# The SBUF tiles of odd length are allocated last, so the tiles behind them move to multiples of 128 bytes

## The chip, the cores and the metric

The kernel runs on one core of a Trainium2 chip. The metric is device time in microseconds of that core. Three runs of the kernel before lie between 255.43 and 256.14 us.

## What is computed

The reference is one gated cross-attention block with top-k, followed by a gated feed-forward network (FFN), both with a residual, on x of shape 4 x 1024 x 256 and a context of 4 x 154 x 256, all in float32:

```python
def _read(query, mem_state, top_k, Wq, bq, Wk, bk, Wv, bv, Wo, bo):
    q = query @ Wq.T + bq
    k = mem_state @ Wk.T + bk
    v = mem_state @ Wv.T + bv
    scores = jnp.einsum('btd,bsd->bts', q, k) * scale
    vals, idx = jax.lax.top_k(scores, top_k)             # top_k is 32
    scores = masked.at[b_ix, t_ix, idx].set(vals)        # the rest is -inf
    attn = jax.nn.softmax(scores, axis=-1)
    return jnp.einsum('bts,bsd->btd', attn, v) @ Wo.T + bo
...
h = jax.nn.relu(jnp.einsum('bsh,hi->bsi', hidden_states, W1) + b1)   # W1 256 x 1024
return jnp.einsum('bsi,ih->bsh', h, W2) + b2
...
x = x + jnp.tanh(g_xattn[0]) * xattn(_layernorm(x), ctx_1024, 32, ...)
x = x + jnp.tanh(g_ffn[0]) * ffn(_layernorm(x), ...)
```

## The kernel before

The 4096 tokens are cut into eight groups of 512 (four tiles of 128 rows). The folded weights (key with query, value with output) are made once. Then for each group: `scores` multiplies tokens and keys, VectorE finds the 32 largest of each row (`topk_round`, `pick`), `transpose_picked` turns the picked weights, `attend` multiplies them with the folded values, VectorE adds the residual, GpSimd normalises, `transpose_x2n` turns the result, and the FFN follows for two tiles (256 tokens) at a time.

A product that must be near float32 precision is made of three matmuls in the type `float32r`, with each operand split in a rounded part ("hi") and a rest ("lo"): hi by hi, hi by lo, lo by hi. In `ffn_in(u, c)` the weights `w1_hi`/`w1_lo` are the stationary operand (128 columns, loaded by an LDWEIGHTS ahead of each matmul) and the tokens `x2nt_hi`/`x2nt_lo` the moving one (256 columns); it has six matmuls, on lines 418 to 420. In `ffn_out(u, c)` the hidden values `hid_hi`/`hid_lo` are stationary and `w2_hi`/`w2_lo` moving; it has six too, on lines 430, 431 (in `hid_hi_products`) and 435 (in `hid_lo_product`). There are 16 units u of eight chunks c, so 768 matmuls of `ffn_in` and 768 of `ffn_out`. `attend(a, p)` is built alike: `pt_hi`/`pt_lo` stationary, `vals_hi`, `vals_lo` and `vals_rest` moving, eight matmuls with 256 columns (lines 384 to 387), 128 in all. The scores (line 345) and transposes (lines 366 and 400) are in plain float32; a float32 product shows as two records in the profile, a transpose as one.

The order of instructions on each engine is written out by hand at the end of each engine's block; semaphores tie the engines together. Nothing in it depends on where tiles lie.

Where a tile lies in a partition of SBUF is set by the order of the `sb(...)` calls alone: each tile begins at the end of the one before, rounded up to 32 bytes. The first one of the kernel begins at byte 16512, a multiple of 128. A tile whose length is not a multiple of 128 bytes (for instance `ctx_in`, 4928 bytes, or `bk_bq`, 8 bytes) shifts all behind it. All strides inside the FFN's tiles are multiples of 512 bytes, so the slices that TensorE takes begin where the tile does, modulo 128. These starts, from the sizes in the code, are as follows for the kernel before (bytes, and the remainder by 128):

```
w1_hi 132480 (0)     w1_lo 140672 (0)     x2nt_hi 203328 and 207424 (64)   x2nt_lo 211520 and 215616 (64)
hid_hi 51616 (32)    hid_lo 59808 (32)    w2_hi 148864 (0)                 w2_lo 157056 (0)
pt_hi 187776 (0)     pt_lo 189824 (0)     vals_hi 117120 (0)               vals_lo 121216 (0), vals_rest 125312 (0)
xt_in 167520, 171616 (96)   keys 99872 (32)   picked 183648 (96)   x2n 199232 (64)   ident 98784 (96)
```

Of the kernel before, what the change touches and what calls it, by code (L numbers as in the profile page):

```python
# [4 lines left out]
B, T, S, D, F = 4, 1024, 154, 256, 1024  # L5
P = 128
TILES = 4
GROUP = TILES * P
GROUPS = B * T // GROUP
PER_BATCH = T // GROUP  # L10
KD = D // P
KF = F // P
# [16 lines left out]
def gated_block(nc, x, x_t, w_kq, ctx_t, w_vo, small, w1, w2, out):  # L29
    f32, f32r = mybir.dt.float32, mybir.dt.float32r  # L30
# [3 lines left out]
    with stack:  # L34
        def sb(name, shape, dt=f32):
            return stack.enter_context(nc.sbuf_tensor(name, shape, dt))
# [4 lines left out]
        def sem(name):  # L41
            return stack.enter_context(nc.semaphore(name))

        wkq_in = sb("wkq_in", [P, KD, 2 * (D + 1)])
        wk_in, wq_in = wkq_in[:, :, 0:D + 1], wkq_in[:, :, D + 1:2 * (D + 1)]
        ctx_in = sb("ctx_in", [P, KD, B * S])
        wvo_in = sb("wvo_in", [P, KD, 2 * D + 1])
        bk_bq = sb("bk_bq", [P, KD])
        mt = sb("mt", [P, KD, D])
        key_bias = sb("key_bias", [P, KD + 1])  # L50

        ctx_u = sb("ctx_u", [P, KD, B * S])
        wo_bv = sb("wo_bv", [P, KD, D])
        neg_mean = sb("neg_mean", [P, 1])
        ones_row = sb("ones_row", [1, P], f32r)
        vo_bias_hi = sb("vo_bias_hi", [P, D], f32r)
        vo_bias_lo = sb("vo_bias_lo", [P, D], f32r)
# [7 lines left out]
        w1_in = sb("w1_in", [P, KD, F])  # L65
        w2_in = sb("w2_in", [P, KF, D])
        x_ring = sb("x_ring", [P, X_RING, TILES * D])
        small_in = sb("small_in", [P, 2 + KF + 2 * D])
        wk, bk = wk_in[:, :, 0:D], wk_in[:, :, D:D + 1]
        wq, bq = wq_in[:, :, 0:D], wq_in[:, :, D:D + 1]  # L70
        wv, wo_t, bv = wvo_in[:, :, 0:D], wvo_in[:, :, D:2 * D], wvo_in[:, :, 2 * D:2 * D + 1]
        b1 = small_in[:, 2:2 + KF]
        bo = small_in[:, 2 + KF:2 + KF + D]
        b2 = small_in[:, 2 + KF + D:2 + KF + 2 * D]

        ident = sb("ident", [P, P])
        ones = sb("ones", [P, P])
        neg_half = sb("neg_half", [P, TILES])

        tanh_g = sb("tanh_g", [P, 2])  # L80
        keys = sb("keys", [P, KD, B * S])
        score_bias = sb("score_bias", [P, B * S])
        mt_stats = sb("mt_stats", [P, KD, 6])
        mt_mean = sb("mt_mean", [P, KD, 2])
        u_col = sb("u_col", [P, KD])
        rest_row = sb("rest_row", [1, P])
        wvo = sb("wvo", [P, KD, D])
        vo_bias = sb("vo_bias", [P, D])

# [9 lines left out]
        w2_lo = sb("w2_lo", [P, KF, D], f32r)  # L99
        b2_pair = sb("b2_pair", [P, 2, D])  # L100

        stats1 = sb("stats1", [P, TILES, 6])
        mv1 = [sb(f"mv1_{i}", [P, TILES, 2]) for i in range(2)]
        norm1 = [sb(f"norm1_{i}", [P, 2, TILES]) for i in range(2)]
        xt_in = [sb(f"xt_in_{i}", [P, KD, GROUP]) for i in range(2)]
        score = sb("score", [P, TILES, S])
        top = sb("top", [P, TILES, TOPK])
        neg_max = sb("neg_max", [P, TILES])
        left = sb("left", [P, TILES, S])
        probs = sb("probs", [P, TILES, S])  # L110
        picked = sb("picked", [P, TILES, 2 * P])
        inv_denom = sb("inv_denom", [P, TILES])
        pt_hi = sb("pt_hi", [P, 2, 2 * P], f32r)
        pt_lo = sb("pt_lo", [P, 2 * P], f32r)


        x2 = [sb(f"x2_{i}", [P, TILES, D]) for i in range(2)]
        stats2 = sb("stats2", [P, TILES, 6])
        mv2 = sb("mv2", [P, TILES, 2])
        norm2 = sb("norm2", [P, 3, TILES])  # L120
        x2n = sb("x2n", [P, TILES, D])
        x2nt_hi = [sb(f"x2nt_hi_{i}", [P, KD, GROUP], f32r) for i in range(2)]
        x2nt_lo = [sb(f"x2nt_lo_{i}", [P, KD, GROUP], f32r) for i in range(2)]

        z_ps = [bank("z_ps0"), bank("z_ps1")]
        y_ps = [bank("y_ps0"), bank("y_ps1")]
# [1286 lines left out]
```

## Time and profile before

| | us |
|---|---|
| time, median of 3 runs | 255.83 (255.43 to 256.14) |
| profiled execution: span from first to last instruction | 254.5 |
| busy: TensorE matmul / weight load | 249.7 / 242.8 |
| busy: VectorE / GpSimd / ScalarE | 177.6 / 171.4 / 152.4 |

The profiled execution's own time is given by its span of 254.5 us; what lies around the span (launch and end) is not in the profile, and the median of the timed runs is 1.3 us above the span. Matmuls overlap in the pipeline, so the time that one costs is read from start to start, not from its duration.

### The profile page before, as it was taken

The page shows a single profiled execution, that of the slowest core. Times are in us where ns is not written, and L with a number is a line of the kernel's source. Part 1 is how long each engine was busy: PE and PEld are TensorE (multiplying, and loading weights), DVE is VectorE, ACT ScalarE, POOL GpSimd, SP SyncE. Part 2 cuts the span into 40 slices and gives each one's busy share as a digit, 9 for nine tenths or more (in the row PEclk, how much of TensorE's full clock was granted, in tenths as well). Part 3 has the DMA queues.
Part 4 walks back from the last instruction along what each step waited for, and adds up shares of the span by engine and source line. Part 5 has one row for each costly group of instructions (what it writes and reads, how often), then busy time and mean ns, then how long its engine had stood idle before and what let it go on. Part 6 is the DMA issues. An engine that isn't in the chain of part 4 may idle for free.

```text
span 254.5 us, 6003 instructions
## 1 busy us (share of the span) xinstructions
PE 249.7 (98%) x2014; PEld 242.8 (95%) x2014; DVE 177.6 (70%) x744; ACT 152.4 (60%) x388; POOL 171.4 (67%) x264
## 2 busy tenths in 40 slices
PE   8999999999999999999999999999999999999995
PEld 7866898999999999999999999999999999999994
DVE  2798999999996398588757794679448795421042
ACT  2576677865664755575466565675566657555652
POOL 3457996897995893569636993669456964696300
PEclk9999999999999999999999999999999999999999
DMA  7992203103312210321120211001100001001011
GB/s 223 379 416 117 66 18 107 27 3 93 115 43 85 82 43 35 91 84 45 41 85 9 76 43 45 0 3 43 43 3 0 10 34 45 1 29 56 0 44 41
DMA packets 6878, 17.30 MB, mean 68 GB/s; under 512 B 800, under 2 KB 2368, under 8 KB 6592
## 3 DMA queue, kind: packets, MB, share of 16 engines
q1 hardware_dynamic: 6848, 16.93, 19.0%
q8 instruction: 16, 0.26, 0.4%
q14 instruction: 14, 0.11, 0.1%
HBM read 12.44 MB, written 4.19 MB: 65 GB/s over the span
## 4 chain that ended last, share of the span: by engine, by line
PE 90%; DVE 6%; POOL 2%; issue 1%; ACT 0%; POOLq 0%; ACTq 0%
PE y_ps L435 11%; PE y_ps L431 11%; PE z_ps L418 11%; PE z_ps L420 11%; PE y_ps L430 11%; PE z_ps L419 11%; PE sc_ps L345 6%; PE pt_ps L366 2%; PE att_ps L400 1%; PE att_ps L387 1%; DVE left L960 1%; PE att_ps L384 1%; PE att_ps L386 1%; PE y_ps L247 1%; PE att_ps L385 1%; DVE top L956 1%
## 5 line engine op out<-in xcount | busy, mean ns | idle before, releaser
L1279 POOL TENSOR_TENSOR hid_lo<-hid,hid_hi 128x256 fp32r<-128x256 f32 x120 | 87.0, 744 | 34.6 <-ACT hid L748 33.9
L747 ACT ACTIVATE hid_hi<-z_ps,small_in 128x256 fp32r<-128x256 f32 x128 | 60.6, 473 | 70.1 <-PE z_ps L420 69.8
L418 PE MATMUL z_ps<-x2nt_hi,w_hi 128*128 128x256 f32 x256 | 73.1, 285 | 0.0
L420 PE MATMUL z_ps<-x2nt_hi,w_lo 128*128 128x256 f32 x256 | 71.5, 279 | 0.0
L419 PE MATMUL z_ps<-x2nt_lo,w_hi 128*128 128x256 f32 x256 | 71.1, 278 | 0.0
L430 PE MATMUL y_ps<-w_hi,hid_hi 128*128 128x256 f32 x248 | 66.0, 288 | 0.0
L431 PE MATMUL y_ps<-w_lo,hid_hi 128*128 128x256 f32 x248 | 64.5, 282 | 0.0
L748 ACT ACTIVATE hid<-z_ps,small_in 128x256 f32<-128x256 f32 x128 | 60.4, 472 | 0.0
L435 PE MATMUL y_ps<-w_hi,hid_lo 128*128 128x256 f32 x248 | 50.4, 282 | 0.0
L418 PEld LDWEIGHTS z_ps<-x2nt_hi,w_hi 128*128 128x128 f32 x256 | 48.3, 188 | 0.0
L419 PEld LDWEIGHTS z_ps<-x2nt_lo,w_hi 128*128 128x128 f32 x256 | 48.2, 188 | 0.0
L420 PEld LDWEIGHTS z_ps<-x2nt_hi,w_lo 128*128 128x128 f32 x256 | 48.1, 188 | 0.0
L431 PEld LDWEIGHTS y_ps<-w_lo,hid_hi 128*128 128x128 f32 x248 | 46.8, 189 | 0.0
L430 PEld LDWEIGHTS y_ps<-w_hi,hid_hi 128*128 128x128 f32 x248 | 46.8, 189 | 0.1
L435 PEld LDWEIGHTS y_ps<-w_hi,hid_lo 128*128 128x128 f32 x248 | 38.4, 189 | 0.2 <-DVE hid_lo L1045 0.2
L960 DVE MATCH_REPLACE8 left<-top,left 128x154 f32<-128x154 f32 x96 | 28.4, 304 | 0.0
L956 DVE MAX8 top<-left 128x8 f32<-128x154 f32 x96 | 25.4, 306 | 0.0
L968 DVE SCALAR_TENSOR_TENSOR picked<-left,probs 128x154 f32<-128x154 f32 x32 | 16.3, 546 | 7.4 <-ACT probs L722 7.4
L1273 POOL TENSOR_TENSOR x<-x,b_pair 128x512 f32<-128x512 f32 x16 | 20.6, 1289 | 0.0
L981 DVE SCALAR_TENSOR_TENSOR x<-att_ps,inv_denom,x_ring 128x256 f32<-128x256 f32 x31 | 13.6, 480 | 8.5 <-PE att_ps L387 8.3
L345 PE MATMUL sc_ps<-keys,xt_in 128*128 128x154 f32 x128 | 19.5, 295 | 0.0
L975 DVE TENSOR_TENSOR pt_lo<-pt_ps,pt_hi 128x256 fp32r<-128x256 f32 x16 | 6.7, 420 | 17.3 <-ACT pt_hi L735 17.3
(155 smaller groups left out, 404.2 us busy)
## 6 DMA issues: line engine op xcount, KB each, us to landing
x_ring<-x SPq DMA_DIRECT2D x8, 512.0 KB, 4.5
out<-x SPq DMA_DIRECT2D x15, 256.0 KB, 2.0
xt_in<-x_t SPq DMA_DIRECT2D x7, 512.0 KB, 3.6
w_in<-w SPq DMA_DIRECT2D x2, 1024.0 KB, 10.8
wkq_in<-w_kq SPq DMA_DIRECT2D x1, 514.0 KB, 3.4
wvo_in<-w_vo SPq DMA_DIRECT2D x1, 513.0 KB, 6.6
xt_in<-x_t SPq DMA_DIRECT2D x2, 256.0 KB, 4.9
ctx_in<-ctx_t SPq DMA_DIRECT2D x1, 462.0 KB, 10.1
```

The source lines that it names most:

```text
L345: last = mm(sc_ps[p][:, t * S:(t + 1) * S], xt_in[n % 2][:, k, rows], keys[:, k, at:at + S], start=k == 0, stop=k == KD - 1)
L418: mm(dst, w1_hi[:, k, cols], hi[:, k, toks], start=k == 0, stop=False)
L419: mm(dst, w1_hi[:, k, cols], lo[:, k, toks], start=False, stop=False)
L420: last = mm(dst, w1_lo[:, k, cols], hi[:, k, toks], start=False, stop=k == KD - 1)
L430: mm(ffn_sum(u, j), hid_hi[:, c % RING, rows], w2_hi[:, c, :], start=opens, stop=False, skip_group_check=True)
L431: mm(ffn_sum(u, j), hid_hi[:, c % RING, rows], w2_lo[:, c, :], start=False, stop=False, skip_group_check=True)
L435: return mm(ffn_sum(u, j), hid_lo[:, c % RING, rows], w2_hi[:, c, :], start=False, stop=c == KF - 1, skip_group_check=True)
L747: func(hid_hi[:, c % RING, :], z_ps[c % 2][:, 0:2 * P], ACT.Relu, bias=b1[:, c:c + 1]).then_inc(hid_hi_made, 1)
L748: func(hid[:, c % RING, :], z_ps[c % 2][:, 0:2 * P], ACT.Relu, bias=b1[:, c:c + 1]).then_inc(hid_made, 1)
L956: nc.vector.max(top[:, j, 8 * r:8 * r + 8], score[:, j, :] if r == 0 else left[:, j, :]).then_inc(topk_step, 1)
L960: nc.vector.match_replace(left[:, j, :], top[:, j, 8 * r:8 * r + 8], score[:, j, :] if r == 0 else left[:, j, :], TAKEN).then_inc(topk_ste ...
L1279: nc.gpsimd.tensor_tensor(hid_lo[:, slot, :], hid[:, slot, :], hid_hi[:, slot, :], ALU.subtract).then_inc(hid_lo_made, 1)
```

## The change

Tiles whose length is not a multiple of 128 bytes, and small ones, are allocated behind all the others; the slices that are taken of them are named there too. No instruction is added, removed or moved: the rows of all five engines read the same before and after, but for line numbers, which are one higher behind line 130 or so.

```diff
-        wkq_in = sb("wkq_in", [P, KD, 2 * (D + 1)])
-        wk_in, wq_in = wkq_in[:, :, 0:D + 1], wkq_in[:, :, D + 1:2 * (D + 1)]
-        ctx_in = sb("ctx_in", [P, KD, B * S])
-        wvo_in = sb("wvo_in", [P, KD, 2 * D + 1])
-        bk_bq = sb("bk_bq", [P, KD])
         mt = sb("mt", [P, KD, D])
-        key_bias = sb("key_bias", [P, KD + 1])
-
-        ctx_u = sb("ctx_u", [P, KD, B * S])
+
         wo_bv = sb("wo_bv", [P, KD, D])
-        neg_mean = sb("neg_mean", [P, 1])
         ones_row = sb("ones_row", [1, P], f32r)
...
-        small_in = sb("small_in", [P, 2 + KF + 2 * D])
...
-        stats1 = sb("stats1", [P, TILES, 6])
-        mv1 = [sb(f"mv1_{i}", [P, TILES, 2]) for i in range(2)]
-        norm1 = [sb(f"norm1_{i}", [P, 2, TILES]) for i in range(2)]
-        xt_in = [sb(f"xt_in_{i}", [P, KD, GROUP]) for i in range(2)]
         score = sb("score", [P, TILES, S])
-        top = sb("top", [P, TILES, TOPK])
...
+        x2nt_hi = [sb(f"x2nt_hi_{i}", [P, KD, GROUP], f32r) for i in range(2)]
+        x2nt_lo = [sb(f"x2nt_lo_{i}", [P, KD, GROUP], f32r) for i in range(2)]
+
+        wkq_in = sb("wkq_in", [P, KD, 2 * (D + 1)])
+        ctx_in = sb("ctx_in", [P, KD, B * S])
+        wvo_in = sb("wvo_in", [P, KD, 2 * D + 1])
+        bk_bq = sb("bk_bq", [P, KD])
+        key_bias = sb("key_bias", [P, KD + 1])
+        ctx_u = sb("ctx_u", [P, KD, B * S])
+        neg_mean = sb("neg_mean", [P, 1])
+        small_in = sb("small_in", [P, 2 + KF + 2 * D])
...
```

The starts after the change, as above:

```
w1_hi 104064 (0)     w1_lo 112256 (0)     x2nt_hi 167040 and 171136 (0)    x2nt_lo 175232 and 179328 (0)
hid_hi 33408 (0)     hid_lo 41600 (0)     w2_hi 120448 (0)                 w2_lo 128640 (0)
pt_hi 151680 (0)     pt_lo 153728 (0)     vals_hi 88704 (0)                vals_lo 92800 (0), vals_rest 96896 (0)
xt_in 138880, 142976 (0)    keys 203808 (32)  picked 147584 (0)    x2n 162944 (0)    ident 78464 (0)
```

## Rows read from the trace of the kernel before

**Rows 1.** The page: span, busy times, granted clock in 40 slices, chain that ended last

```profile
span 254.5 us, 6003 instructions
PE 249.7 (98%) x2014; PEld 242.8 (95%) x2014; DVE 177.6 (70%) x744; ACT 152.4 (60%) x388; POOL 171.4 (67%) x264
PEclk9999999999999999999999999999999999999999
PE 90%; DVE 6%; POOL 2%; issue 1%; ACT 0%; POOLq 0%; ACTq 0%
```

**Rows 2.** Waits of TensorE: who waited for whom, us in total, times, longest

```profile
PE y_ps L247 <- DVE ones L872: 1.0, 1, 1.0
PE att_ps L400 <- POOL x2n L1265: 0.4, 1, 0.4
```

**Rows 3.** Busy time by stretch: start:end, length, then each engine's busy us

```profile
100.00:140.00 40.00, 40.00 (x344) 40.00 (x343) 28.56 (x124) 24.81 (x65) 26.25 (x43) 1.00 0.20 62
140.00:180.00 40.00, 40.00 (x344) 40.00 (x343) 30.33 (x141) 23.90 (x62) 31.04 (x47) 1.00 0.09 33
```

**Rows 4.** TensorE in order of time: start, duration; two chunks of `ffn_in`

```profile
148.34 0.28 PE L418 MATMUL z_ps<-x2nt_hi,w_hi 128*128 128x256 f32 x1
...
148.69 0.28 PE L418 MATMUL z_ps<-x2nt_hi,w_hi 128*128 128x256 f32 x1
...
149.60 0.28 PE L420 MATMUL z_ps<-x2nt_hi,w_lo 128*128 128x256 f32 x1
149.72 0.28 PE L430 MATMUL y_ps<-w_hi,hid_hi 128*128 128x256 f32 x1
```

**Rows 5.** The same view: three chunks of `ffn_out`, then two of `ffn_in`

```profile
143.40 0.28 PE L430 MATMUL y_ps<-w_hi,hid_hi 128*128 128x256 f32 x1
...
145.29 0.40 PE L435 MATMUL y_ps<-w_hi,hid_lo 128*128 128x256 f32 x2
145.53 0.29 PE L418 MATMUL z_ps<-x2nt_hi,w_hi 128*128 128x256 f32 x1
...
146.92 0.28 PE L430 MATMUL y_ps<-w_hi,hid_hi 128*128 128x256 f32 x1
```

**Rows 6.** The same view: the eight matmuls of an `attend`

```profile
130.39 0.28 PE L384 MATMUL att_ps<-vals_hi,pt_hi 128*128 128x256 f32 x1
130.51 0.28 PE L385 MATMUL att_ps<-vals_lo,pt_hi 128*128 128x256 f32 x1
130.62 0.28 PE L386 MATMUL att_ps<-vals_hi,pt_lo 128*128 128x256 f32 x1
130.74 0.28 PE L387 MATMUL att_ps<-vals_rest,pt_hi 96*128 96x256 f32 x1
130.86 0.28 PE L384 MATMUL att_ps<-vals_hi,pt_hi 128*128 128x256 f32 x1
...
131.34 0.28 PE L418 MATMUL z_ps<-x2nt_hi,w_hi 128*128 128x256 f32 x1
```

**Rows 7.** The same view: an `attend` right behind an `ffn_out`

```profile
60.27 0.28 PE L384 MATMUL att_ps<-vals_hi,pt_hi 128*128 128x256 f32 x1
...
61.23 0.29 PE L418 MATMUL z_ps<-x2nt_hi,w_hi 128*128 128x256 f32 x1
```

**Rows 8.** Chain that ended last, by piece: start us, us, what

```profile
151.99 1.05 PE sc_ps L345 x8
```

**Rows 9.** Groups of ScalarE: busy us, mean ns, idle before

```profile
L735 ACT ACTIVATE pt_hi<-pt_ps 128x512 fp32r<-128x512 f32 x16 | 9.6, 598 | 10.7 <-PE pt_ps L366 10.7
L739 ACT ACTIVATE x2nt_hi<-att_ps 128x512 fp32r<-128x512 f32 x8 | 4.8, 598 | 2.6 <-PE att_ps L400 2.6
```

More of the change, by code:

```diff
@@ L67, in gated_block @@
         x_ring = sb("x_ring", [P, X_RING, TILES * D])
-        small_in = sb("small_in", [P, 2 + KF + 2 * D])
[L69 to L74, printed above, removed]
         ident = sb("ident", [P, P])
         ones = sb("ones", [P, P])
[L78 to L86, printed above, removed]
         wvo = sb("wvo", [P, KD, D])
@@ L100, in gated_block @@
         b2_pair = sb("b2_pair", [P, 2, D])
+        xt_in = [sb(f"xt_in_{i}", [P, KD, GROUP]) for i in range(2)]
+        top = sb("top", [P, TILES, TOPK])
+        picked = sb("picked", [P, TILES, 2 * P])
+        pt_hi = sb("pt_hi", [P, 2, 2 * P], f32r)
+        pt_lo = sb("pt_lo", [P, 2 * P], f32r)
+        x2 = [sb(f"x2_{i}", [P, TILES, D]) for i in range(2)]
+        x2n = sb("x2n", [P, TILES, D])
+        x2nt_hi = [sb(f"x2nt_hi_{i}", [P, KD, GROUP], f32r) for i in range(2)]
[8 more added lines that the diff above has]
+        small_in = sb("small_in", [P, 2 + KF + 2 * D])
+        neg_half = sb("neg_half", [P, TILES])
+        tanh_g = sb("tanh_g", [P, 2])
+        keys = sb("keys", [P, KD, B * S])
+        score_bias = sb("score_bias", [P, B * S])
+        mt_stats = sb("mt_stats", [P, KD, 6])
+        mt_mean = sb("mt_mean", [P, KD, 2])
+        u_col = sb("u_col", [P, KD])
+        rest_row = sb("rest_row", [1, P])
         stats1 = sb("stats1", [P, TILES, 6])
@@ L110, in gated_block @@
         probs = sb("probs", [P, TILES, S])
-        picked = sb("picked", [P, TILES, 2 * P])
         inv_denom = sb("inv_denom", [P, TILES])
-        pt_hi = sb("pt_hi", [P, 2, 2 * P], f32r)
-        pt_lo = sb("pt_lo", [P, 2 * P], f32r)
-        x2 = [sb(f"x2_{i}", [P, TILES, D]) for i in range(2)]
         stats2 = sb("stats2", [P, TILES, 6])
@@ L120, in gated_block @@
         norm2 = sb("norm2", [P, 3, TILES])
-        x2n = sb("x2n", [P, TILES, D])
-        x2nt_hi = [sb(f"x2nt_hi_{i}", [P, KD, GROUP], f32r) for i in range(2)]
-        x2nt_lo = [sb(f"x2nt_lo_{i}", [P, KD, GROUP], f32r) for i in range(2)]
+        wk_in, wq_in = wkq_in[:, :, 0:D + 1], wkq_in[:, :, D + 1:2 * (D + 1)]
+        wk, bk = wk_in[:, :, 0:D], wk_in[:, :, D:D + 1]
+        wq, bq = wq_in[:, :, 0:D], wq_in[:, :, D:D + 1]
+        wv, wo_t, bv = wvo_in[:, :, 0:D], wvo_in[:, :, D:2 * D], wvo_in[:, :, 2 * D:2 * D + 1]
+        b1 = small_in[:, 2:2 + KF]
+        bo = small_in[:, 2 + KF:2 + KF + D]
+        b2 = small_in[:, 2 + KF + D:2 + KF + 2 * D]
         z_ps = [bank("z_ps0"), bank("z_ps1")]
```

## Prediction

> **What bounds the kernel now.** I read the page first. TensorE is busy 249.7 of 254.5 us, its clock was granted in full in every slice (the 2.4 GHz level), and 90% of the chain that ended last is TensorE's [rows 1]. The waits say the same: the longest wait of a matmul is 1.0 us at the very start, and those behind it are parts of a microsecond [rows 2]. From 60 us on TensorE is busy in every stretch, 344 matmul records in 40 us, while VectorE, ScalarE and GpSimd have 9 to 15 us free in each such stretch [rows 3]. So the end of the kernel is set by how fast TensorE gets through a fixed list of matmuls. The change adds and removes none. Only one thing can move the time by much: the step from one matmul's start to the next, and whether it hangs on where the operands lie.
>
> The busy durations don't tell that step, since matmuls overlap. The starts in the order of time do. I took stretches in which one kind of matmul runs on its own, and divided by the count.
>
> - `ffn_in`, moving operand at 64 (mod 128), stationary at 0: the twelve from 148.34 to 149.72 take 1.38 us, 115.0 ns each. Inside it, the eight from 148.69 to 149.60 take 0.91 us, 113.8 ns each; the first three, right behind an `ffn_out`, take 0.35 us, 117 ns each [rows 4]. The other stretch of twelve, 145.53 to 146.92, takes 1.39 us, 115.8 ns each [rows 5]. I use 115.4 ns, the mean of the two.
> - `ffn_out`, moving at 0, stationary at 32: the eighteen from 143.40 to 145.53 take 2.13 us, 118.3 ns each [rows 5].
> - `attend`, moving at 0, stationary at 0: the eight from 130.39 to 131.34 take 0.95 us, 118.8 ns each [rows 6], and the eight from 60.27 to 61.23 take 0.96 us, 120.0 ns each [rows 7].
>
> These three have the same type, the same 128 columns loaded and the same 256 streamed (`attend` has one of 96 rows in four). What differs is the distance between the two operands, modulo 128: 64 in `ffn_in`, 32 in `ffn_out`, 0 in `attend`. The quickest is the one in which the two lie half of 128 bytes apart, and the slowest the one in which both begin at a multiple of 128.
>
> **The change, part by part.**
>
> *The FFN's tiles.* After the change every one of the 1536 FFN matmuls has moving and stationary operand at 0. The kernel before has exactly this case in its trace: `attend`. So I take the step of `attend` for both. `ffn_in` goes from 115.4 to 118.8 ns: 768 x 3.4 = 2.6 us more. `ffn_out` goes from 118.3 to 118.8 ns: 768 x 0.5 = 0.4 us more. Together 3.0 us.
>
> The bounds of this term come from the same rows. The first three steps of the `attend` at 130.39 (behind an undisturbed `ffn_in`) take 0.35 us to 130.74, 116.7 ns each [rows 6]; if that were the steady step, `ffn_in` would lose 768 x 1.3 = 1.0 us and `ffn_out` win 768 x 1.6 = 1.2 us: -0.2 us. The `attend` that comes in behind an `ffn_out` stays at 120.0 ns [rows 7]; with that, 768 x 4.6 + 768 x 1.7 = 4.8 us more. I choose 118.8 because it is the mean over a whole `attend`, and because its second four (130.86 to 131.34) take 120 ns each, no less than the first: nothing in it settles to 113.8, as `ffn_in` does after three steps.
>
> *`attend` itself.* Its operands stay at 0 both: no change. Its neighbours change, worth a few ns in 16 places: nothing.
>
> *Scores and transposes.* The stationary operands move from 96 or 64 to 0, `keys` stays at 32. Eight score records take 1.05 us, 131 ns each for 154 columns [rows 8]. That is more than the 256-column matmuls take, so the columns themselves (plain float32) are what is paid, not the weight load. I take nothing; if they moved by the 3.4 ns of `ffn_in` either way it were 128 x 3.4 = 0.4 us, kept in the range.
>
> *The other engines.* ScalarE writes 128 x 512 to `pt_hi` (at 0) in 598 ns and to `x2nt_hi` (at 64) in 598 ns [rows 9]: the start doesn't matter to it. VectorE and GpSimd are the less asked; should one of their groups change by a few per cent, the 9 to 15 us that they have free in each 40 [rows 3] hide it. The loads of x and `xt_in` are in rings that are filled well ahead, and TensorE shows no wait for one [rows 2]. Nothing from these. With a slower TensorE there is only more cover.
>
> *The sum.* 254.5 + 3.0 = 257.5 us of span. The median of the runs is 1.3 us above the profiled span, so 258.8 us. Interleaved single chunks of `ffn_in` are common in the written order, and in these the slow first steps weigh more, so its gain from lying at 64 is a little smaller than in the stretches I read; the steps of 120.0 pull the other way. I leave it at 258.8.
>
> **The rivals.**
>
> *Alignment helps: faster.* The delay could come from operands that don't begin at a multiple of 128: `hid_hi` at 32 makes the weight load slow, and `attend` is slow for another reason (its 96-row matmul, which no FFN matmul resembles, or high address bits). Then `ffn_out` falls to the best step seen, 113.8 ns: 768 x 4.5 = 3.5 us less, and `ffn_in` without a disturbed neighbour falls from 115.4 to 113.8: 1.2 us less. Time 255.8 - 4.7 = 251.1 us. For it speaks that `ffn_out` is the only one of the three with a stationary operand that doesn't begin at a multiple of 128, and never gets to 113.8. Against it: `ffn_in` has its moving operand off 128 and is the fastest; and the very first step of `attend`, before its 96-row matmul, is 0.12 us [rows 6]. It decides the sign if the FFN's common step at 0 and 0 comes out under 116.8 ns, the mean of 115.4 and 118.3. Chance 0.22.
>
> *No change: the start doesn't matter at all.* The steps of the three kinds would then be set by something else in them (how PSUM regions alternate, which semaphores are signalled), and stay. Time 255.8 us. Against it speaks that `ffn_in` and `attend` both write one PSUM region several times in a row, and still differ by 3.4 ns. The same time comes out if `ffn_in` loses what `ffn_out` wins, as in the lower bound above. Chance 0.14. The Trainium skill, "TensorE: Matmul & The Clock Gate", Part 2 (step 1, LDWEIGHTS), speaks for this rival: TensorE reads the moving operand and the weights through two independent SBUF ports, and loading the next weights takes nothing from the running matmul. "SBUF — State Buffer" (Specifications) gives lines of 16 bytes, and every tile here begins at a multiple of 32 before and after. By these pages nothing happens and the sum is 0; no page has a price for two operands at the same place modulo 128. The rows' difference of 3.4 ns between equal shapes is what keeps me from it.
>
> *As forecast: slower*, chance 0.64.
>
> **How the numbers follow.** A measurement of this kernel can tell about 0.3% from no change, which is 0.8 us. Slower by more than that, over 256.6 us: 0.64. Within: 0.14, the no-change rival and the lower bound. Faster: 0.22. The range reaches up to 255.8 + 4.8 + 0.4 = 261.0, and I put 261.4 for what steps above 120 ns would add; downward it takes in the no-change case and the first part of the faster one, to 254.2. It leaves out most of the faster rival (0.18) and a little above. The likeliest case's own range is 256.6 to 261.0.
>
> **What would show it.** In the profile after, the twelve `ffn_in` matmuls of two chunks in a row should take 1.42 to 1.44 us instead of 1.38, with no stretch that settles at 0.91 us for eight; `ffn_out`'s eighteen should stay at 2.13 to 2.16 us; an `attend` at 0.95 us; 40 us should hold some 339 records instead of 344; a score group of eight still 1.05 us. The prediction is wrong if `ffn_out` falls under 2.08 us for eighteen while `ffn_in` holds its 1.38 (the faster rival), or if nothing in these stretches moves (the second). It is wrong in another way if TensorE begins to wait in the middle of the kernel, for a row of VectorE or GpSimd that has grown.

## The result, and the profile after

The changed kernel takes 259.93 us (median of 4 runs, 259.63 to 260.59) against 255.82 us of the kernel before (4 runs): 1.0163 times as long, 95% interval 1.0141 to 1.0185. It is slower by 4.1 us.

The page of the profile after, against [rows 1]:

```profile
span 257.8 us, 6003 instructions
PE 253.2 (98%) x2014; PEld 246.6 (96%) x2014; DVE 176.7 (69%) x744; ACT 152.4 (59%) x388; POOL 171.0 (66%) x264
PEclk9999999999999999999999999999999999999999
PE 90%; DVE 6%; POOL 1%; issue 1%; ACT 0%; POOLq 0%; ACTq 0%
```

The other engines' busy times are what they were to 0.9 us; TensorE's grew by 3.5 us with the same 2014 records, and its share of the chain is again 90%. Its waits are those of [rows 2] (the longest is 1.0 us at the start, the next 0.4 us). No wait has come in. What has changed is the pace. By stretch, to be held against [rows 3] (1.00 behind the brackets is the granted clock):

```profile
100.00:140.00 40.00, 40.00 (x337) 40.00 (x336) 27.41 (x118) 24.68 (x65) 25.87 (x41) 1.00 0.17 60
140.00:180.00 40.00, 40.00 (x336) 40.00 (x336) 29.68 (x138) 23.02 (x61) 29.65 (x46) 1.00 0.10 35
```

336 or 337 matmuls fit in 40 us where there were 344, at the full clock in both. The mean granted clock of the whole execution after is 0.998, but the missing part lies at its end (0.86 from 255.2 to 257.8 us), where no matmul runs, so the clock does not explain the loss. The order of time shows in which matmuls the pace is lost: two chunks of `ffn_in`, then two of `ffn_out` (lines are one higher than before):

```profile
146.62 0.28 PE L419 MATMUL z_ps<-x2nt_hi,w_hi 128*128 128x256 f32 x1
...
147.22 0.28 PE L421 MATMUL z_ps<-x2nt_hi,w_lo 128*128 128x256 f32 x1
147.34 0.28 PE L419 MATMUL z_ps<-x2nt_hi,w_hi 128*128 128x256 f32 x1
...
148.06 0.28 PE L431 MATMUL y_ps<-w_hi,hid_hi 128*128 128x256 f32 x1
...
149.26 0.40 PE L436 MATMUL y_ps<-w_hi,hid_lo 128*128 128x256 f32 x2
149.50 0.28 PE L419 MATMUL z_ps<-x2nt_hi,w_hi 128*128 128x256 f32 x1
```

Twelve `ffn_in` matmuls take 1.44 us, 120 ns each, against 1.38 in [rows 4]; twelve `ffn_out` matmuls take 1.44 us too, 120 ns each. No stretch settles to 113.8 ns any more. Over the whole trace behind 55 us (steps of less than 160 ns, from the starts) the mean step of `ffn_in` went from 115.3 to 119.9 ns, of `ffn_out` from 118.3 to 119.8, of `attend` from 118.9 to 120.0, and most steps are 120 ns to the nanosecond. 768 x 4.6 + 768 x 1.5 + 128 x 1.1 ns = 4.8 us. That counts every matmul of the three kinds; without the about 94 that start before 43 us, where nothing is lost (see below), it is 4.5 us.

The span grew by only 3.3 us because the start of one execution differs from another's by up to 1.3 us: the first group of scores after starts at 9.39 us, the same group at 10.39 us in the trace before, and anywhere from 9.26 to 10.60 us in the full kernels below. From there to the end of the span it is 248.5 us after and 244.1 us before, 4.4 us more. Two groups of scores that lie far apart take the start out as well. After:

```profile
42.19 1.05 PE sc_ps L346 x8
...
182.03 1.05 PE sc_ps L346 x8
```

The same two of the kernel before:

```profile
43.17 1.05 PE sc_ps L345 x8
...
180.19 1.05 PE sc_ps L345 x8
```

139.84 us against 137.02 us: 2.8 us lost over the middle of the kernel, 2.1%, at an even pace. From the first scores to the first group shown here nothing is lost (32.80 us against 32.78): only about 94 of the 1664 matmuls of these kinds lie there, and TensorE still waits for other engines between them. The scores themselves still take 1.05 us for eight records, as in [rows 8].

### The profile page after: what moved, and what is told of

Its sections match the earlier page's. It is cut to its first block, busy times and chain, and to the rows that moved or that the text cites. A ratio compares the mean times of both kernels' runs of the same rounds, so it can differ in the third digit from the quotient of the medians.

```text
span 257.8 us, 6003 instructions
## 1 busy us (share of the span) xinstructions
PE 253.2 (98%) x2014; PEld 246.6 (96%) x2014; DVE 176.7 (69%) x744; ACT 152.4 (59%) x388; POOL 171.0 (66%) x264
## 4 chain that ended last, share of the span: by engine, by line
PE 90%; DVE 6%; POOL 1%; issue 1%; ACT 0%; POOLq 0%; ACTq 0%
PE z_ps L421 11%; PE z_ps L419 11%; PE z_ps L420 11%; PE y_ps L436 11%; PE y_ps L431 11%; PE y_ps L432 11%; PE sc_ps L346 6%; PE pt_ps L367 2%; PE att_ps L401 1%; DVE left L961 1%; PE att_ps L385 1%; PE att_ps L388 1%; PE att_ps L386 1%; PE att_ps L387 1%; PE y_ps L248 1%; DVE top L957 1%
## 5 line engine op out<-in xcount | busy, mean ns | idle before, releaser
L419 PE MATMUL z_ps<-x2nt_hi,w_hi 128*128 128x256 f32 x256 | 74.0, 289 | 0.0
L421 PE MATMUL z_ps<-x2nt_hi,w_lo 128*128 128x256 f32 x256 | 72.5, 283 | 0.0
L420 PE MATMUL z_ps<-x2nt_lo,w_hi 128*128 128x256 f32 x256 | 72.4, 283 | 0.0
L431 PE MATMUL y_ps<-w_hi,hid_hi 128*128 128x256 f32 x248 | 66.7, 290 | 0.0
L420 PEld LDWEIGHTS z_ps<-x2nt_lo,w_hi 128*128 128x128 f32 x256 | 49.1, 192 | 0.0
L419 PEld LDWEIGHTS z_ps<-x2nt_hi,w_hi 128*128 128x128 f32 x256 | 49.1, 192 | 0.0
L421 PEld LDWEIGHTS z_ps<-x2nt_hi,w_lo 128*128 128x128 f32 x256 | 49.0, 192 | 0.0
L432 PEld LDWEIGHTS y_ps<-w_lo,hid_hi 128*128 128x128 f32 x248 | 47.5, 192 | 0.0
L431 PEld LDWEIGHTS y_ps<-w_hi,hid_hi 128*128 128x128 f32 x248 | 47.4, 191 | 0.1
```

What stands on the lines that cost most here:

```text
L419: mm(dst, w1_hi[:, k, cols], hi[:, k, toks], start=k == 0, stop=False)
L420: mm(dst, w1_hi[:, k, cols], lo[:, k, toks], start=False, stop=False)
L421: last = mm(dst, w1_lo[:, k, cols], hi[:, k, toks], start=False, stop=k == KD - 1)
L431: mm(ffn_sum(u, j), hid_hi[:, c % RING, rows], w2_hi[:, c, :], start=opens, stop=False, skip_group_check=True)
L432: mm(ffn_sum(u, j), hid_hi[:, c % RING, rows], w2_lo[:, c, :], start=False, stop=False, skip_group_check=True)
```

## The experiments

The theory stated before them: the step of a 256-column `float32r` matmul depends on the distance between where its moving operand and the next weights begin in SBUF. Rivals: the start of one operand by itself counts; alignment as such helps and something else slowed the kernel; the region (high address bits) counts. All spacers are tiles that nothing uses; an element of theirs is 4 bytes, so 16 elements shift what lies behind by 64 bytes. "d" is the start of the moving tile less that of the stationary one.

**One tile group moved.** `e1_x2nt_64`, on the changed kernel:

```diff
+        sb("pad_0", [P, 16])
         x2nt_hi = [sb(f"x2nt_hi_{i}", [P, KD, GROUP], f32r) for i in range(2)]
```

> The changed kernel with 64 bytes put in ahead of x2nt_hi, so that the moving operand of the first FFN layer begins at 64 modulo 128 again; its weights, the second layer and attend stay at 0. Distance theory (the step depends on how far apart moving and stationary operand begin, modulo 128; 0 is the worst): the first layer's step goes back from 120 ns to about 115, 768 x 4.7 ns = 3.6 us less than the changed kernel, about 256.3 us; the second layer stays at 120. Alignment theory (what begins off a multiple of 128 is slow): no gain, 260 us or more. High address bits theory (the tiles' region, not the start modulo 128, sets the step): 260 us.

Measured: 258.65 us, 1.0105 of the kernel before (1.0077 to 1.0132). It moved the right way, by 1.3 us instead of 3.6. `ffn_in`'s mean step is 118.2 ns, with stretches of 118 ns in a row, not 115. So the first layer does react to 64 bytes, and rivals that expected nothing are out, but 64 is not what the kernel before has. There d is 70848, which is 64 modulo 128 and 192 modulo 256 (and modulo 512); here it is 64 modulo 256.

**Stationary tiles at 64, moving at 0.** `e2_stationary_64`:

```diff
+        sb("pad_0", [P, 16])
         hid = sb("hid", [P, RING, 2 * P])
...
+        sb("pad_1", [P, 16])
         w1_in = sb("w1_in", [P, KD, F])
...
```

and in the same way ahead of and behind `w1_hi`/`w1_lo` and `pt_hi`/`pt_lo`.

> The changed kernel with the stationary tiles (hid, w1_hi, w1_lo, pt_hi, pt_lo) at 64 modulo 128 and the moving ones (x2nt, w2, vals) at 0. Distance theory: all three kinds are 64 apart and fall to about 113.5 ns: 1536 x 6.5 ns + 128 x 6.5 ns = 10.8 us less than the changed kernel, about 249 us, and some 6.5 us below the kernel before. Theory that the moving operand's start alone counts (64 is quick, 0 is slow): all stay at 120 ns, 260 us. Alignment theory: slower than 260 us.

Measured: 256.88 us, 1.003 (1.0018 to 1.0043). 3 us less than the changed kernel, where the distance theory wanted 10.8 and both rivals none or a loss. The trace: some stretches of `ffn_in` settle at 113 to 114 ns, others, and nearly all of `ffn_out`, run at 118. The theory's sign was right and its size wrong.

**All at 64.** `e3_all_64` has spacers of 16 elements ahead of `hid`, `w1_in`, `vals_hi`, `b2_pair`, `pt_hi`, `x2` and `x2nt_hi`.

> Moving and stationary tiles of the FFN and of attend all at 64 modulo 128, so none begins at a multiple of 128 but all are 0 apart. Distance theory: 120 ns throughout, 260 us, as the changed kernel. Theory that the moving operand's start counts: about 113.5 ns, 249 us. Alignment theory: slower than 260 us.

Measured: 259.56 us, 1.0136 (1.0116 to 1.0157). So the kernel in which none of these tiles begins at a multiple of 128 is as slow, to 0.4 us, as the one in which all do. All tiles are 0 apart modulo 128 only: modulo 256, which turns out below to be the period, d is 0 in `ffn_in` but 128 in `ffn_out` and `attend`, and the steps are less even than after the change (mean 119.1 ns in both layers). Neither "a moving operand at 64 is quick" nor "alignment helps" (nor that misalignment costs) survives.

**Moving at 96, stationary at 32.** `e4_96_and_32` has spacers of 8, 24, 8, 16, 8 and 24 elements ahead of `hid`, `w1_in`, `w1_hi`, `w2_hi`, `b2_pair` and `x2nt_hi`.

> Moving FFN tiles at 96, stationary FFN tiles at 32 modulo 128: 64 apart, and neither at a multiple of 64. attend stays at 0 and 0. Distance theory: FFN about 113.5 ns, 1536 x 6.5 ns = 10 us less than the changed kernel, about 250 us. Theory that a weight load from 32 costs 4 ns by itself: about 117.5 ns, 256 us. Alignment theory: 260 us or more.

Measured: 256.25 us, 1.0024 (1.0006 to 1.0043), like the kernel with the stationary tiles at 64, but mirrored: here stretches of `ffn_out` settle at 113 ns, with weights that begin at 32, and most of `ffn_in` runs at 118. The time is that of the rival in which a load from 32 costs 4 ns (256 us), but the trace speaks against it: `ffn_out` reaches 113 ns with such loads, so a weight load from 32 is not slow by itself.

**The distances of before at other places.** `e5_distances_of_before` and `e6_before_shifted`. The first is the changed kernel with

```diff
+        sb("pad_0", [P, 16])
         hid = sb("hid", [P, RING, 2 * P])
...
+        sb("pad_1", [P, 248])
         w1_hi = sb("w1_hi", [P, KD, F], f32r)
...
+        sb("pad_2", [P, 136])
         pt_hi = sb("pt_hi", [P, 2, 2 * P], f32r)
...
+        sb("pad_3", [P, 40])
         x2nt_hi = [sb(f"x2nt_hi_{i}", [P, KD, GROUP], f32r) for i in range(2)]
```

the second the kernel before with `sb("pad_0", [P, 16])` ahead of all.

> The changed kernel with spacers that restore the distances between moving and stationary tiles of the kernel before, modulo 1024 (x2nt - w1 = 192, w2 - hid = -32, vals - pt = 0), at other places: x2nt at 96, w1 at 32, w2 at 32, hid at 64 modulo 128, and in the lower regions of the changed kernel. If the distance modulo 512 or 1024 is what counts: the kernel before, 255.8 us. If starts modulo 128 by themselves count, or the region: not 255.8, but 257 to 261 us.

> The kernel before with one spacer of 64 bytes ahead of all tiles: every start moves by 64 bytes, every distance stays. Distance theory: 255.8 us, within 0.3%. If each operand's own start counts (x2nt now at 0, w1 at 64): 257 to 260 us.

Measured: 255.91 us, 1.0007 (0.9988 to 1.0026), and 255.97 us, 1.0004 (0.9982 to 1.0025). Both equal the kernel before. `e5` keeps the changed kernel's order of tiles and regions, and none of its FFN and `attend` tiles starts where it did before modulo 128; restoring the distances modulo 1024 alone gives the whole 4.1 us back. Its windows hold 343 matmuls, close to [rows 3]:

```profile
100.00:140.00 40.00, 40.00 (x343) 40.00 (x342) 28.43 (x125) 24.63 (x66) 26.18 (x44) 1.00 0.20 66
```

This is the run that settles the cause: the distance, not a start and not the region.

**The disputed cost by itself.** `m1_table`, TensorE alone:

```python
MV_STARTS = range(0, 512, 32)
ST_STARTS = range(0, 128, 32)
...
            for b in ST_STARTS:
                for a in MV_STARTS:
                    if n:
                        pe.wait_ge(ran, n)
                    for _ in range(RUN):
                        last = pe.matmul(ps[:, 0:256], stationary[:, b // 4:b // 4 + P], moving[:, a // 4:a // 4 + 2 * P],
                                         start=True, stop=True)
                    n += 1
                    last.then_inc(ran, 1)
```

`RUN` is 24. Each series begins when the one before has ended.

> No kernel of the reference: TensorE alone runs 64 series of 24 equal float32r matmuls (128 columns loaded, 256 streamed); the moving operand starts at a = 0, 32, ..., 480 and the stationary one at b = 0, 32, 64, 96 bytes behind multiples of 512. Output is x copied, nothing of the reference is computed. Distance theory: the settled step depends on a - b modulo 512 alone: 120 ns where it is 0, 113 or 118 where it is 192, about 118 at 64 and at 480. If starts alone count: rows or columns of the table are constant. If nothing of this counts outside the full kernel (other engines make the delay): one value everywhere.

The step, mean of the last twelve of each series in ns, worked out from the starts in the trace (a down, b across; the first series, right behind 5.2 us without a matmul, ran at 213 ns a step and is left out: 256 columns in 213 ns are 1.2 in a ns, which fits the 1.2 GHz level, though the profile gives the full clock there):

```
   a   b=0    b=32   b=64   b=96
   0    -     118.3  113.3  119.0
  32  116.7   120.1  118.2  113.3
  64  117.8   117.8  120.0  118.3
  96  120.1   117.8  116.7  120.0
 128  118.4   120.1  117.8  116.7
 160  117.2   118.8  120.0  117.8
 192  113.3   117.1  118.4  120.0
 224  118.3   113.3  117.0  120.1
 256  120.0   118.3  113.3  117.3
 288  116.7   120.0  118.2  113.3
 320  117.8   117.8  120.0  118.2
 352  120.1   117.8  117.8  120.0
 384  120.0   120.0  117.8  116.7
 416  117.4   120.1  120.1  117.8
 448  113.3   117.5  118.9  120.1
 480  118.2   113.4  117.3  118.5
```

Along each diagonal of equal a - b the value is nearly constant, and it repeats with 256: 120.0 to 120.1 at 0, 116.7 to 117.8 at 32, 117.8 at 64, 120.0 to 120.1 at 96, 118.4 to 120.1 at 128, 117.0 to 117.5 (and once 119.0) at 160, 113.3 to 113.4 at 192, 118.2 to 118.3 at 224. Three series in the view by stretch (bounds are the starts of a series and of the next), a = 192, 96 and 64 with b = 0:

```profile
26.73:29.80 3.07, 3.01 (x24) 1.00 0.00 0
17.22:20.41 3.19, 3.13 (x24) 1.00 0.02 5
14.07:17.22 3.15, 3.09 (x24) 1.00 0.20 82
```

24 matmuls each, and 3.07, 3.19 and 3.15 us. VectorE, ScalarE and GpSimd stand still here, so they don't make the delay. The table also gives the values of the kernels: `ffn_in` before has d = 192 (113.3 ns settled), `ffn_out` before 224 (118.3), everything after has 0 (120.0).

**All pairs at 192.** In the kernels with stationary tiles at 64 and at 32, d was 192 in both layers, but not from one layer's moving tile to the other's weights. `e7_all_pairs_192` has spacers of 32, 48, 16, 48, 16 and 48 elements ahead of `hid`, `vals_hi`, `w1_hi`, `w2_hi`, `b2_pair` and `x2nt_hi`.

> The changed kernel with spacers so that every moving tile of FFN and attend begins at 192 modulo 256 and every stationary one at 0: the distance is 192 within each kind of matmul and also from one kind to the next (x2nt to hid, w2 to w1). Distance theory, with the table of the series (192 modulo 256 settles at 113.3 ns, all else at 117 to 120): 1664 matmuls at 113.5 ns, some 1664 x 6.5 ns = 10.8 us less than the changed kernel, about 249 us. If the slow mode of 118 ns, in which a part of the two kernels with stationary tiles at 64 and at 32 ran, comes from something other than the distance across kinds: 254 to 256 us, as those two.

Measured: 253.36 us, 0.9908 of the kernel before (0.9877 to 0.9938): faster than both kernels, by 2.4 and 6.6 us, though 4 us short of what was expected. The trace shows the reason. A stretch of eighteen `ffn_out` matmuls, and a stretch of twelve of `ffn_in`:

```profile
114.81 0.28 PE L437 MATMUL y_ps<-w_hi,hid_hi 128*128 128x256 f32 x1
...
116.85 0.28 PE L425 MATMUL z_ps<-x2nt_hi,w_hi 128*128 128x256 f32 x1
```

```profile
138.72 0.28 PE L425 MATMUL z_ps<-x2nt_hi,w_hi 128*128 128x256 f32 x1
...
140.13 0.28 PE L437 MATMUL y_ps<-w_hi,hid_hi 128*128 128x256 f32 x1
```

2.04 us for eighteen is 113.3 ns; 1.41 us for twelve is 117.5 ns, with the same distance. At 192 there are two modes, each of which goes on for chunk after chunk. Some 70% of the steps behind 55 us are 113 or 114 ns; the means are 114.8 ns in `ffn_in` and 114.6 in `ffn_out`. This was in the earlier runs too, and was read there as a wrong size of the theory.

**Other column counts, finer starts, and what comes before.** `m2_columns` is the same program with other series (stationary operand at 0):

```python
SERIES = ([[(RUN, 512, a)] for a in range(0, 256, 32)] + [[(RUN, 384, a)] for a in range(0, 256, 32)]
          + [[(RUN, 128, a)] for a in range(0, 256, 32)] + [[(RUN, 256, a)] for a in range(160, 225, 4)]
          + [[(12, 256, a), (RUN, 256, 192)] for a in (0, 64, 96, 128, 224)]
          + [[(12, 256, a), (RUN, 256, 0)] for a in (64, 192)])      # (count, columns, a)
```

> No kernel of the reference, output is x copied: TensorE alone, series of 24 equal float32r matmuls with the stationary operand at 0 and the moving one at a, streaming 512, 384, 128 columns (a = 0 to 224 by 32), then 256 columns with a = 160 to 224 by 4 bytes, then 12 matmuls at another distance straight before 24 at 192 (or at 0). If the delay arises because the weight load of 128 columns just fills the time of 256 streamed columns, it is gone at 512 (about 216 ns for every a) and at 384 (162 ns), and at 128 columns the load alone sets the step (about 110 to 113 ns for most a). If the stream is slowed by itself: 512 columns show twice the spread of 256. After a disturbed start the series at 192 returns to 113.3 ns within some ten matmuls; if a slow mode holds, it stays at 118.

The means of the last twelve steps: with 128 columns 111.7 to 111.9 ns for every a; with 384 columns 173.3 to 176.7; with 512 columns 227.1 at a = 0, 228.9 at 64 and 232.8 to 234.2 elsewhere. With 256 columns and starts between 160 and 224: 116.7 at 204, 208 and 220, 115.5 at 188, 121.6 at 216, and 118.5 to 120.0 at most others. So only the case of 128 columns went as the first guess said (the load alone sets the step); with longer streams the delay is not gone, and at 512 columns it is 0 that is quickest and 192 that is slow (one series each; the one at 0 is the first of the program, and seven of its steps, of 426 ns and more, are not in the mean). The series at 192 returned to 113.3 ns behind series at 0, 96 and 128, and stayed at 117.8 behind series at 64 and 224. A series at 192 by itself, behind a pause, also ran at 117.8 here, while all eight such series of `m1_table` ran at 113.3 or 113.4. Two series at 192 by stretch, behind 0 and behind 64, 36 matmuls in both:

```profile
167.81:172.30 4.49, 4.43 (x36) 1.00 0.00 0
172.30:176.87 4.57, 4.51 (x36) 1.00 0.00 0
```

**The transposes too.** `e8_transposes_too` is `e7` with 48 more elements ahead of `ident` and 16 ahead of `wvo`, so that the transposes' moving operand is at 192 as well.

> The kernel with all pairs at 192, and ident, the moving operand of the transposes, at 192 modulo 256 as well. In the kernel with all pairs at 192 some stretches run at 117.8 ns, the slow one of two modes that the series show at 192, and these stretches follow transposes or scores. If the distance between the transposes' operands and the next weights decides which mode is entered: 250 to 252 us. If it doesn't: 253.4 us.

Measured: 253.8 us, 0.9919 (0.9896 to 0.9942): no better. The mean step is 115.4 ns in both layers. Again some stretches are at 113.3 and some at 117.8, only other ones. What decides the mode in the kernel is not found.

**The change undone in one part.** `e9_first_layer_192` puts a spacer of 48 elements ahead of `x2nt_hi` in the changed kernel; `e10_second_layer_224` one of 8 ahead of `hid` and one of 56 ahead of `w1_in`.

> The changed kernel with one part undone: x2nt 192 bytes further, so that the first layer's distance is 192 modulo 256 as in the kernel before; second layer and attend stay at 0. Distance theory: first layer about 115.3 ns, 768 x 4.7 ns = 3.6 us less than the changed kernel, 256.3 us. Rival (it is the second layer's or the whole arrangement's change that costs): 259.9 us.

> The changed kernel with the other part undone: hid 32 bytes further, so that the second layer's distance is 224 modulo 256 as in the kernel before; the first layer stays at 0. Distance theory: second layer 118.3 ns, 768 x 1.5 ns = 1.2 us less than the changed kernel, 258.7 us. With the rival that the second layer's change is the main cost: 256 us.

Measured: 256.31 us, 1.0023 (1.0004 to 1.0041), and 259.05 us, 1.0115 (1.0092 to 1.0139). Undoing the first layer's distance gives 3.6 us back, undoing the second's 0.9 us: together 4.5 us, against 4.1 us of the whole. The two are not cleanly separate. In `e9` the mean step of `ffn_in` is 115.7 ns, but that of `ffn_out` fell too, from 119.8 to 118.6 ns, though its own distance stayed 0; in `e10` it is 118.4 ns, and `ffn_in`, left at 0, fell from 119.9 to 119.2. So the distance of one kind also shows in the steps of the other. From the first scores to the end of the span, which takes the differing starts out, the two give back 3.9 and 1.5 us of 4.4 us: the parts need not add up exactly.

## Why the prediction was right, point by point

- **What bounds the kernel.** Right. TensorE is busy all the time, the step from start to start is the only quantity that moved, and the ten full kernels follow it.
- **The FFN's tiles, the main term.** Right in mechanism, too small in size. `attend` was the right stand-in: after the change all three kinds run at one step. But the step is 120.0 ns, not 118.8. I took the mean of an `attend` of eight, which begins behind an `ffn_in` at another distance; its first steps still carry that, and its second four, at 120 ns, were the settled value, as was the `attend` behind an `ffn_out` [rows 7]. The term was 3.0 us, its upper bound 4.8 us; the timed runs give 4.1 us (3.6 to 4.7), the traces from the first scores on 4.4 us, and the steps behind 43 us 4.5 us. The count was a little too large: all 768 matmuls of each layer were put in, though nothing was lost in the first 43 us. What was mis-sized is the step: 1.2 ns too little on each of the 1536 matmuls.
- **First layer against second.** Forecast 2.6 and 0.4 us; undone one by one they are worth 3.6 and 0.9 us, with an effect of each on the other's steps that the prediction did not have.
- **The distance modulo 128.** Half right. That it is the distance and not the start is shown by `e5`, `e6` and the table of `m1_table`; `e3` agrees. The period is 256 bytes, not 128: 64 gives 118 ns and 192 gives 113.3. The sign counts too: the 32 bytes of `ffn_out` are 224 by moving less stationary (118.3 ns), and 32 the other way gives 116.7 to 117.8. The reading that half of 128 is the best distance rested on the three values at hand and doesn't hold. The trace before held one distance of each kind and couldn't tell these apart, and the prediction didn't need it, since `attend` had the distance 0 by either count.
- **`attend`, scores, transposes, other engines.** `attend` was costed at nothing and costs 128 x 1.1 ns = 0.14 us. The scores' eight records stay at 1.05 us. The other engines are busy as before and no wait has come in. Their free time in [rows 3] was 9 to 16 us in 40, not 9 to 15; nothing hangs on it.
- **The faster rival** fell as the prediction said it would be seen: `ffn_out` takes more, not less. Its guess on high address bits is ruled out by `e5`, and alignment as such by `e3`.
- **The rival of no change.** The rule of the Trainium skill ("TensorE: Matmul & The Clock Gate", Part 2, step 1) that loading weights takes nothing from the running matmul is not borne out here for `float32r`: with TensorE alone at work, 24 matmuls with their loads take 3.07 or 3.19 us by the distance of the two operands. Whether the stream or the load is the one that is held up, and by which part of the read path, was not measured; that two reads of one memory meet at some distances and miss at others fits the table, but it was only argued.

What stays open: which of the two modes a stretch at 192 enters. By their mean steps, `e7` would gain some 2.6 us and `e8` some 3.7 us more if it were always the quick one (an estimate: the mean steps less 113.3 ns, times 768, 768 and 128).

## What to carry to other kernels

When TensorE is the bound and 128 columns are loaded for each 256 streamed (here 113.3 to 120 ns a step by the distance, where 128 streamed columns gave 111.7 at any), read the step from start to start for each kind of matmul, at the places where it has settled, and write beside it where both operands begin; a gap of some 5% between equal shapes can be the distance between the tiles. A tidy alignment of all tiles is the arrangement to be wary of. At multiples of 128 bytes all distances become 0 or 128 modulo 256, 118.4 to 120.1 ns in the table; here they all became 0, 120.0 ns. A distance of 192 bytes gave 113.3 to 117.8. The best distance belongs to the column count and has to be measured for it. And when a short run of a kind stands in for a long one, take its last steps, not its mean.

## What the runs showed of the hardware that was not expected

- The step of 256-column matmuls repeats with 256 bytes in the distance, to 2 ns, and lies between 113.3 and 121.6 ns; a shift of 4 bytes counts (120.0 ns at 184, 115.5 at 188).
- With 512 columns the step is 227.1 to 234.2 ns, and the shortest of the eight distances tried is 0; with 128 columns it is 111.7 to 111.9 ns at any distance.
- At the distance 192 two settled modes exist, 113.3 and 117.8 ns. Behind series at 0, 96 and 128 it was the quick one, behind 64 and 224 the slow one; behind a pause both occurred, so what decides is open.
- The first scores start between 9.26 and 10.60 us in twelve traces, of kernels whose setup differs in addresses alone, so a single span is not good for differences under 1 us.
